# A wait for the preceding group's landing before each group of gathers in an attention loop

**Profile.** The page is one execution under the profiler, slowest core; times in us unless marked ns, Lnnn a source line. Parts: engine busy times, 40 slices in busy tenths (PEclk is TensorE's granted clock), DMA queues, the critical chain, the costliest instruction groups (busy, mean ns, idle before and its releaser), DMA issues. The chain is left out here.

```text
span 8473.0 us, 99226 instructions
## 1 busy us (share of the span) xinstructions
PE 5342.4 (63%) x23566; PEld 3613.1 (43%) x23567; DVE 4277.7 (50%) x9690; ACT 1503.6 (18%) x2795; POOL 3707.2 (44%) x3869
## 2 busy tenths in 40 slices
PE   6855555555555455548958997566666666656485
PEld 5433333333333333335634443444454444434363
DVE  5356565655565555652445000555555555546533
ACT  2122222222222222223422332000000000000131
POOL 4544444444545454313232001565665565655224
PEclk8977777777777777759979998777777777777598
DMA  4522222222222222122322443222232222222134
GB/s 148 175 64 68 73 70 74 69 73 70 77 66 75 69 76 67 53 101 100 94 79 90 163 163 146 84 86 81 87 89 85 84 87 82 87 74 79 64 120 137
DMA packets 359383, 768.49 MB, mean 91 GB/s; under 512 B 90754, under 2 KB 224800, under 8 KB 345952
## 3 DMA queue, kind: packets, MB, share of 16 engines
q0 software_dynamic: 173952, 488.48, 20.1%
q1 hardware_dynamic: 178256, 272.40, 9.3%
q10 hardware_dynamic: 7056, 6.43, 0.2%
HBM read 573.37 MB, written 208.31 MB: 92 GB/s over the span
## 5 line engine op out<-in xcount | busy, mean ns | idle before, releaser
L854 POOL DMA_INDIRECT rg_ring<-y_dram,src_at x1616 | 1540.0, 953 | 1734.7 <-POOLq L945 701.4
L854 POOL DMA_INDIRECT ga_ring<-h_dram,src_at x1616 | 1548.0, 958 | 1648.1 <-SPq L846 1162.6
L1655 PE MATMUL rg_psS<-rg_ring,rg_hot_w 128*128 x4032 | 1207.3, 459 | 282.3 <-issue 274.3
L1079 PE MATMUL ga_psS<-ga_msg,ga_hot 128*128 128x280 f32 x4032 | 1299.1, 481 | 100.9 <-issue 52.6
L1655 PEld LDWEIGHTS rg_psS<-rg_ring,rg_hot_w 128*128 128x128 f32 x4032 | 918.2, 234 | 573.6 <-issue 412.8
L1079 PEld LDWEIGHTS ga_psS<-ga_msg,ga_hot 128*128 128x128 f32 x4032 | 924.6, 238 | 404.8 <-DVE ga_msg L1218 89.7
L1464 PE MATMUL rr_psY<-rr_wr,rr_xt 128*128 128x512 f32 x1568 | 676.4, 595 | 2.7 <-DMA rr_xt<-x_dram 2.7
L1768 DVE TENSOR_SCALAR rg_hot_t<-rg_psB,pair_node,place 128x1024 bf16<-128x1024 f32 x255 | 341.6, 1339 | 649.8 <-PE rg_psB L954 614.3
L1218 DVE SCALAR_TENSOR_TENSOR ga_msg<-ga_psW,ga_ring 128x2112 f32<-128x2112 f32 x253 | 592.1, 2340 | 0.0
L1204 DVE SCALAR_TENSOR_TENSOR ga_hot<-ga_psN,pair_node,dstf 128x1024 f32<-128x1024 f32 x255 | 327.0, 1282 | 491.5 <-DMA mo_xt<-xt_dram 485.4
L1100 PE MATMUL ga_psX<-ga_split,ga_hot_t 128*128 x2032 | 106.3, 188 | 701.3 <-DVE ga_split L1198 436.5
(11 more groups left out here) (337 smaller groups left out, 8331.7 us busy)
## 6 DMA issues: line engine op xcount, KB each, us to landing
y_dram<-rr_big SPq DMA_DIRECT2D x98, 1024.0 KB
f_x<-xg_dram SPq DMA_DIRECT2D x224, 128.0 KB
yg_dram<-f_y SPq DMA_DIRECT2D x224, 128.0 KB
ga_ring<-h_dram,src_at POOLq DMA_INDIRECT x1616
rg_ring<-y_dram,src_at POOLq DMA_INDIRECT x1616
xg_dram<-x SPq DMA_DIRECT2D x2, 6272.0 KB, 34.6
f_w<-L_ffn_W SPq DMA_DIRECT2D x16, 512.0 KB
h_dram<-op_row SPq DMA_DIRECT2D x49, 136.0 KB
```

Source lines behind the costliest of these rows:

```text
L854: p.indirect_dma_start(ring[:, (g % R) * G + j, :], None, table, bass.IndirectOffsetOnAxis(ap=rows[:, g * G + j:g * G + j + 1], axis=0)).t ...
L1079: o = pe.matmul(psS[:, u % 2, 0:MROW], hot[:, u, j, :], msg[:, u % 2, j, :], start=j == 0, stop=j == G - 1)
L1655: o = pe.matmul(psS[:, u % 2, 0:C], hot_w[:, u % 2, j, :], rows[:, j, :], start=j == 0, stop=j == G - 1)
```

**Timings so far.**

- time, median of 3 runs: 8452.91 us (8452.05 to 8469.15)
- the profiled execution: its own time: 8474.76 us
- the profiled execution: span: 8473.0 us
- TensorE / VectorE / ScalarE / GpSimd busy: 63% / 50% / 18% / 44% of the span
- gathers of the attention loop: count, mean on GpSimd: 1616, 958 ns
- GpSimd idle before them, waiting for room: 1162.6 us in 157 waits
- first step to last step of the attention loop: about 435 to 3630 us

**Reference program.**

```python
h = (x @ W).reshape(n, HEADS, OUT_C)
a1 = jnp.sum(h * attn_l, axis=-1)
a2 = jnp.sum(h * attn_r, axis=-1)
e = jax.nn.leaky_relu(a1[src] + a2[dst], negative_slope=NEG_SLOPE)
seg_max = jax.ops.segment_max(e, dst, num_segments=n)
ex = jnp.exp(e - seg_max[dst])
denom = jax.ops.segment_sum(ex, dst, num_segments=n)
message = h[src] * (ex / denom[dst])[:, :, None]
out = jax.ops.segment_sum(message, dst, num_segments=n)
```

**Modification.** Before it begins a group of the attention loop, GpSimd now waits also until all eight gathers of the group before have landed (each adds 16 to the semaphore of its ring slot). The second layer's loop calls the same function without the new argument and is as before. The number of gathers, their order and what they fetch stay.

```diff
-def gather_groups(nc, z, block, k, table, rows, ring, gathered, room, go, begun=0):
+def gather_groups(nc, z, block, k, table, rows, ring, gathered, room, go, begun=0, landed=False):
 
 
     @block.gpsimd
@@ -864,6 +864,8 @@
         for g in range(begun, z.NG):
             if g >= R:
                 p.wait_ge(room, g - R + 1)
+            if landed:
+                p.wait_ge(gathered[(g - 1) % R], 16 * G * ((g - 1) // R + 1))
             p.sem_inc(go, 1)
             fetch(p, k, table, rows, ring, gathered, g)
 
@@ -1028,7 +1030,7 @@
         numbers(nc, k, sem, psN)
         with nc.Block() as block:
             report_groups(nc, z, block, k, gathered, ready, room, messages, BASE - 1, flags, flagged)
-            gather_groups(nc, z, block, k, k.h_dram, k.src_at, ring, gathered, room, go, R)
+            gather_groups(nc, z, block, k, k.h_dram, k.src_at, ring, gathered, room, go, R, landed=True)
```

**Outcome.** New time over old: 0.9224, so faster.

The kernel after takes 7799.72 us (median of 8 runs, 7794.63 to 7823.22) against 8460.34 us before (median of 8), a ratio of 0.9224 with a 95% interval of 0.9212 to 0.9236: 661 us less. Forecast were 8200 us and 7880 to 8640.

The account below looks back on a forecast made before the run. The prediction took the attention loop to be paced by consumption, not by GpSimd. From 8453 us it took 450 us of ended stalls and added 200 us of pauses, giving about 8200 us, range 7880 to 8640.

Parts of the forecast that it names:

- the place: Attention loop: something between TensorE's results and VectorE is held up while gathers run close together; VectorE idles 1050 us, 12%.
- the two stalls of VectorE: Attention loop: VectorE idle 564.9 us before a step's first reduction and 485.4 us before the one-hot, each within a sixteen-gather burst.
- how much of the stall the break ends: Attention loop: the pause between a burst's two groups ends some 40% of VectorE's stall, giving back about 450 us.
- the price: Attention loop: some 97 bursts at 2 us lengthen GpSimd's own work by about 200 us, counted as bursts ending later.
- the 12 us that GpSimd idles per burst: Attention loop: GpSimd's idle time per burst, into which the added waits of about 200 us in all would go.
- a pause at the loop's start: Attention loop's start: 2.14 us between two groups, taken as the size of one landing, about 2 us.
- The low end of the range: Whole kernel: 7880 us, the fast end of the forecast range, stated without a derivation.

**Why the prediction was wrong in size and right in direction.**

**The main cause.** While GpSimd issues gathers every 1.26 us, the semaphore updates of TensorE's matmuls come late, by 7.1 us in the median where they are late (102 of 248 transposes), and VectorE waited 1050 us (564.9 and 485.4) in the attention loop for matmuls that had long ended by the trace. The wait for the landing ends each run after eight gathers instead of sixteen, the late updates come out in that break, and the waits fall to 263 us (249.7 and 13.0); the kernel takes 661 us less. With as many bytes brought in by plain DMAs from SyncE and no gather from GpSimd, the waits vanish and the kernel takes 0.868 (0.866 to 0.870) of the time before; with gathers of 128 bytes a row in place of 1088, GpSimd's instructions being the same, it takes 0.9995 (0.998 to 1.001). So it is the gathers that GpSimd issues, and not their bytes.

**Right: the place.** The prediction said that the two stalls of VectorE belong to bursts of gathers, that nothing needed comes from the burst, and that something between TensorE's results and VectorE is held up. It read this from the rows of the trace, and it held.

**Wrong: how much of the stall the break ends.** The prediction took some 40%, about 450 us (43% of 1050), with no row to say so. It was 788 of 1050 us, 75%. A stall could last until a burst of sixteen was nearly or wholly over; now it ends in the break behind a group of eight: the longest wait of the reduction fell from 19.5 to 4.3 us.

**Wrong: the price.** The prediction counted 97 pauses of one landing, 2 us each, and added all 200 us to the loop as bursts that end later, though it had itself put them into the 12 us that GpSimd idles per burst. The count was off: the wait stands before every group, and 191 of GpSimd's 194 idle times between groups last 2.3 to 2.9 us. The size was about right, 2.55 us in place of 2, by luck: it was taken from a pause at the loop's start that is no landing, as GpSimd then waits for none, and its own record just before that gather is of a wait for room. The Trainium skill, "DMA: Bandwidth & Descriptors", section "Anatomy of one DMA — SWDGE (gpsimd) path", gives a DMA of this kind a fixed cost of about 2.0 us. The traces agree: a gather lands 2.0 us after it begins with 128 bytes a row, and 2.5 us with 1088. But the pauses were not added to the loop. They went into GpSimd's idle time (1162.6 us of waiting for room before, 67.5 after) until GpSimd itself set the pace. The price appears elsewhere, as waits for groups that have not landed: VectorE's wait for their logits rose from 13.4 to 169.6 us, 156 us. 788 less 156 is 632 of the 658 us that the loop lost.

**Missed: the bound that decides.** Eight gathers at 1.26 us and one landing are 10.1 + 2.5 = 12.6 us for a group (measured: 12.6 in the mean), and 195 groups take about 2460 us. With the 2 us that the prediction itself took for a landing it would have been 12.1 us and 2360 us. With the stalls mostly gone the loop goes by this pace: it is 2513 us long, 60 us above 195 times what GpSimd takes for a group. The same 60 us stand in two runs in which GpSimd fills a dummy tile in place of the wait (13.1 us for a group and a loop of 2610 us with the fills between groups; 12.6 and 2511 with one fill behind each gather). The second of them has only 10 us of waits for late updates left and is no faster, so the 263 us that the change leaves cost it next to nothing. With a loop of 2460 us in place of 3171 the kernel would take about 8453 - 3171 + 2460 = 7740 us; 7800 were measured. The low end of the range, 7880 us, lay above what the trace allowed.

**What the break is not.** The landing itself is not needed: fills of GpSimd between the groups, with no look at any landing, took 0.930 (0.927 to 0.932) of the time before, and one fill behind each gather, which widens the spacing from 1.26 to 1.48 us and leaves no pause as long as a landing, 0.918 (0.916 to 0.921). The same fill made small, 1.34 us apart, gave 0.959 (0.955 to 0.963). The waits for late updates go with the spacing: 1050, 687 and 10 us at 1.26, 1.34 and 1.48 us.

**Open.** Which part of GpSimd's gathers holds the matmuls' updates was not settled. It is not the number of bytes, and passing on gathers ahead of time is not needed for it: with the small fill and its wait, which stops that, 687 of 1050 us of the waits remained. Whether GpSimd's work on a gather does it or the handling of its indirect DMA afterwards is open, and so is whether a matmul's results were written on time and only its update was held, since the profile models where a matmul ends. The second layer's loop, which the change left alone, shows the same sign in the kernel before, VectorE waiting by name for a DMA that is no part of that loop (total us, times, longest us):

```profile
DVE rg_picked L1735 <- DMA x_dram<-rr_xt: 461.7, 54, 22.9
DVE rg_low L1698 <- DMA x_dram<-rr_xt: 216.9, 26, 22.0
```

Of the recorded updates of three groups of that loop's matmuls, 253 of 450 came over 1 us late where the matmul ended in a run of gathers, and 9 of 192 elsewhere. Whether a break would shorten these waits was not tried.

**What to carry to other kernels.**

When an engine waits on a result whose producer ended long ago, compare the end of the producing instruction with the moment of its semaphore's update, and see what ran in between; a nonsensical releaser in a row of waits is a hint that the update came later than the profile can connect with its producer. If gathers from GpSimd run through that stretch, space them out or break their runs: here 0.2 us more for each gather (1.48 in place of 1.26) was worth 8% of the kernel. And when a change takes stalls away, work out the pace of the next engine in line before choosing the low end of a range.

**What the runs showed of the hardware.**

- Semaphore updates of TensorE's matmuls came late (median 7.1 us where they were; the longest wait that came of it 19.5 us) while GpSimd issued indirect DMAs every 1.26 us. In the kernel before, lateness begins about four gathers into a run, and the last held updates come out some 2.6 us after the last gather of a run of eight has begun and 3.8 us after that of a run of sixteen (medians). At 1.48 us between gathers 52 of 248 are still late, by 1.4 us in the median.
- Updates of the other engines kept their time, and so did those that TensorE's sequencer makes by itself (none of 438 over 1 us late, against 298 of 722 of the matmuls). The landings kept theirs: a gather's last completion count came 2.45 us after its start, in the median, at every place of a run of sixteen.
- The Trainium skill, "SBUF — State Buffer", section "Who interferes with whom", says that PE and ACT never wait on anyone. No run here shows a port of SBUF at work, so none tests it. What the others learned of TensorE's matmuls did come late while GpSimd issued gathers (298 of 722 updates).
- A gather of 128 rows takes GpSimd 0.96 us and 0.30 us to the next, with 1088 bytes a row as with 128.
